# The first turn beside the experts in another order: the router's selection amid the scores, the fourth chunk's weights loaded ahead of the routing weights

## The edit

Only the order of the first turn and of SyncE's queue changes, and one wait. SyncE loads the gate and up weights of chunk 3 first, and only then waits for the router's weights to store them; this holds for the experts by themselves as well. VectorE selects amid the maxima of the first pair and normalises at the head of the turn. ScalarE copies the tokens one half of the scores earlier, takes the exponentials before the turn, and has its sweeps, SiLUs and saves in another order. TensorE transposes the weights right behind chunk 0 and spreads the chunks otherwise over the scores. The scores of token tile 2 (`nth(s, t) == 2`, first two banks) wait for an earlier save of tile 1, the one that frees their bank.

```diff
@@ Experts.sync
-        router.store_weights(sp)
-        for n in range(OWN, OWN + 2):
-            self.load_weights(sp, n)
         for k in range(CH):
             sp.wait_ge(m.gu_done, b * CH + (k + 1))
             if k + BUFS < CH:
                 self.load_gu(sp, k + BUFS)
             if BUFS <= k + 1 < CH:
                 self.load_d(sp, k + 1)
+            if k == 0:
+                router.store_weights(sp)
+                for n in range(OWN, OWN + 2):
+                    self.load_weights(sp, n)
@@ scores, TensorE
+                    elif u % 2 == 0 and nth(s, t) == 2 and u < 4:
+                        pe.wait_ge(m.R_ready, b * (NS * 4) + (2 + 4 + u // 2 + 1))
@@ first turn, TensorE
                         scores(other[0], coming, 0)
                         up(at)
-                        up(at + 1)
-                        scores(other[0], coming, 1)
-                        down(at)
-                        scores(other[1], coming, 0)
-                        up(at + 2)
-                        down(at + 1)
-                        down(at + 2)
                         if beside:
                             router.transpose(pe, ident)
+                        up(at + 1)
+                        down(at)
+                        scores(other[0], coming, 1)
+                        up(at + 2)
+                        scores(other[1], coming, 0)
+                        down(at + 1)
                         up(at + 3)
                         scores(other[1], coming, 1)
+                        down(at + 2)
@@ ScalarE, before the turn
-                    if beside and (t, half) == (0, 1):
+                    if beside and (t, half) == (0, 0):
                         router.keep_tokens(act)
+                    if beside and (t, half) == (1, 0):
+                        router.exponentials(act)
@@ first turn, ScalarE
+                        chunk(at)
                         sweep(pair, 1, s, 0)
-                        chunk(at)
-                        router.exponentials(act)
                         sweep(pair, 1, s, 1)
                         save_scores(other[0], coming, 0)
+                        sweep(pair, 2, s, 0)
+                        chunk(at + 1)
                         save_scores(other[0], coming, 1)
-                        chunk(at + 1)
-                        sweep(pair, 2, s, 0)
                         sweep(pair, 2, s, 1)
                         chunk(at + 2)
+                        sweep(pair, 3, s, 0)
                         save_scores(other[1], coming, 0)
-                        sweep(pair, 3, s, 0)
+                        sweep(pair, 3, s, 1)
                         chunk(at + 3)
-                        sweep(pair, 3, s, 1)
                         save_scores(other[1], coming, 1)
@@ VectorE, before the turn
+                    if beside and (t, half) == (1, 0):
+                        router.select(dve)
@@ first turn, VectorE
+                        router.normalise(dve)
                         first_sums(pair, s, 0)
                         first_sums(pair, s, 1)
+                        coming_maxima(coming, other, 0)
                         update(pair, 0)
-                        coming_maxima(coming, other, 0)
-                        router.select(dve)
+                        chunk(at)
                         coming_maxima(coming, other, 1)
-                        chunk(at)
                         sums(1, 0)
                         sums(1, 1)
                         coming_maxima(coming, other, 2)
+                        update(pair, 1)
                         coming_maxima(coming, other, 3)
-                        update(pair, 1)
-                        router.normalise(dve)
+                        sums(2, 0)
                         chunk(at + 1)
-                        sums(2, 0)
+                        router.keep_transposed(dve)
+                        sums(2, 1)
+                        update(pair, 2)
                         coming_maxima(coming, other, 4)
-                        sums(2, 1)
+                        coming_maxima(coming, other, 5)
                         chunk(at + 2)
-                        coming_maxima(coming, other, 5)
-                        update(pair, 2)
-                        router.keep_transposed(dve)
                         sums(3, 0)
                         sums(3, 1)
                         coming_maxima(coming, other, 6)
+                        coming_maxima(coming, other, 7)
                         chunk(at + 3)
-                        coming_maxima(coming, other, 7)
                         update(pair, 3)
```

## The computation

```
for _ in range(3):
    scores = einsum('bhsd,hnd->bhsn', xi, K) * beta
    w = entmax15(scores); xi = einsum('bhsn,hnd->bhsd', w, V)
```

```
probs = softmax(t @ gate_w.T); topv, topi = top_k(probs, 6)
cw[token, topi] = topv / sum(topv)
out = x + sum_e cw_e * (silu(t @ eg_e.T) * (t @ eu_e.T)) @ ed_e.T + shared
```

## Baseline

| | |
|---|---|
| runs | 2223.22, 2223.49, 2225.11 us, median 2223.49 |
| profiled execution, its time and its span | 2224.24 us, 2222.4 us |
| PE, PEld busy | 1917.9 us (86%), 1534.6 us (69%) |
| DVE, ACT, POOL busy | 1394.5 us (63%), 1043.9 us (47%), 694.9 us (31%) |
| mean granted TensorE clock | 0.953 of full speed |

### Profiler output for the unedited kernel

How to read it: one execution, slowest core, us unless ns; L and a number is a source line. 1 busy time by engine, 2 the same in 40 slices (tenths; PEclk the granted TensorE clock), 3 DMA queues, 4 the chain that set the end, 5 groups by cost and what they waited for, 6 DMA issues and landing times. The chain is left out here.

```text
span 2222.4 us, 33012 instructions
## 1 busy us (share of the span) xinstructions
PE 1917.9 (86%) x9338; PEld 1534.6 (69%) x9338; DVE 1394.5 (63%) x3745; ACT 1043.9 (47%) x2455; POOL 694.9 (31%) x1056
## 2 busy tenths in 40 slices
PE   5675479999799898998789988999879998999898
PEld 4554467777577776777677776777657776777777
DVE  4789955443699975443789994442679995544211
ACT  2475544442476544441457653443356753444111
POOL 0344423330244323330233431332133341433022
PEclk9877789999899999999999999999999999999999
DMA  2222211101222302100032212110123221110164
GB/s 97 88 72 96 90 61 47 35 22 44 74 84 88 104 28 75 42 28 22 35 113 100 85 60 76 35 35 8 45 91 100 84 93 62 36 35 22 43 213 156
DMA packets 75842, 151.22 MB, mean 68 GB/s; under 512 B 9328, under 2 KB 36720, under 8 KB 75696
## 3 DMA queue, kind: packets, MB, share of 16 engines
q1 hardware_dynamic: 65328, 139.04, 19.2%
q10 hardware_dynamic: 10368, 10.49, 1.5%
HBM read 134.16 MB, written 15.34 MB: 67 GB/s over the span
## 5 line engine op out<-in xcount | busy, mean ns | idle before, releaser
L537 PE MATMUL bank<-tT_hi,wgu 128*128 128x512 f32 x800 | 293.6, 428 | 47.4 <-DMA wgu<-wgu_split 34.8
L1167 DVE BATCH_NORM_STATS2 bn_True<-r_True 128x6 f32<-128x512 f32 x432 | 269.5, 693 | 39.3 <-ACT r_True L1031 39.0
L835 POOL TENSOR_SCALAR r_True<-R_True,tau_True 128x256 f32<-128x256 f32 x432 | 197.1, 475 | 197.3 <-DVE tau_True L1194 197.3
L1425 POOL TENSOR_SCALAR prob_rest<-prob_rest,rinv_rest 128x128 f32<-128x128 f32 x192 | 136.7, 727 | 317.1 <-DVE rinv_rest L1601 317.1
L520 POOL TENSOR_TENSOR act_g<-act_g,cwB 128x512 f32<-128x512 f32 x88 | 112.1, 1274 | 377.8 <-ACT act_g L555 377.8
L1031 ACT ACTIVATE r_True<-R_True,neg_tau_True 128x256 f32<-128x256 f32 x432 | 179.3, 497 | 84.7 <-DVE tau_True L1194 84.7
L537 PEld LDWEIGHTS bank<-tT_hi,wgu 128*128 128x128 f32 x800 | 155.7, 195 | 87.6 <-DMA wgu<-wgu_split 36.1
L1020 ACT ACTIVATE R_True<-bank,one_less_max_True 128x256 f32<-128x256 f32 x288 | 111.9, 470 | 192.4 <-DVE one_less_max_True L1147 192.4
L888 PE MATMUL bank<-fold_G,wT_True 128*128 128x256 f32 x768 | 176.1, 382 | 26.2 <-ACT R_True L1020 17.0
L547 PE MATMUL bank<-wd,hidden 128*128 128x256 f32 x800 | 188.8, 380 | 5.3 <-DVE hidden L563 5.3
L888 PEld LDWEIGHTS bank<-fold_G,wT_True 128*128 128x128 f32 x768 | 143.2, 190 | 52.0 <-ACT R_True L1020 22.2
(11 more groups left out here) (254 smaller groups left out, 3990.9 us busy)
## 6 DMA issues: line engine op xcount, KB each, us to landing
wgu<-wgu_split SPq DMA_DIRECT2D x100, 512.0 KB, 3.5
wqkv_rest<-in_wqkv SPq DMA_DIRECT2D x45, 384.0 KB, 3.0
wgu_split<-parts SPq DMA_DIRECT2D x25, 512.0 KB, 2.9
wd<-in_wd SPq DMA_DIRECT2D x100, 128.0 KB, 3.5
cwB<-cw_dram SPq DMA_DIRECT2D x32, 256.0 KB, 3.9
whole<-in_wgu SPq DMA_DIRECT2D x25, 256.0 KB, 3.3
wo_rest<-in_wo ACTq DMA_DIRECT2D x3, 2048.0 KB, 10.7
wqkv_first<-in_wqkv SPq DMA_DIRECT2D x15, 384.0 KB, 3.1
```

Of the source, the lines that this page charges most:

```text
L537: last = pe.matmul(self.ps[bank[which]][:, :], self.wgu[:, n % BUFS, w, which, c, :], t[:, c, :], start=(i == 0), stop=(i == len(terms) - 1))
L835: last = pool.tensor_scalar(r[:, i, j, e, :], R[:, pair[i], j, e, :], BIG, tau[:, i, 2 * j + e:2 * j + e + 1], ALU.min, ALU.max)
L1167: dve.bn_stats(bn[:, k % 2, i, j, :], r[:, i, j, :, :].rearrange("p e n -> p n e")).then_inc(m.stats_done, 1)
L1425: pool.tensor_scalar(prob[:, t, 0:w], prob[:, t, 0:w], rinv[:, t:t + 1], 1.0, ALU.mult, ALU.mult).then_inc(m.prob_ready, 1)
```

## A guess before measuring

VectorE's waits in the first turn, behind a late weight load, were taken as the bound. Waits 45.3 + selection 6.0 - new waits 6.3 + last stage 5.3 = 50.3 us less: 2173 us, range 2165 to 2181.

## Timing with the edit

Run time went down by 2.5%.

The changed kernel takes 2167.43 us at the median (2164.98 to 2169.72), the kernel before 2223.88: 56.5 us less, ratio 0.9745 (95% interval 0.9728 to 0.9762). Forecast were 2173 us and 50.3 us less. The profiled execution took 2168.89 us with a span of 2167.0 us.

The account below looks back on a forecast made before the run.

Parts of the forecast that it names:

- What bounds the turn: First turn: whatever keeps VectorE waiting counts in full; waits of 16.3, 14.5 and 14.5 us, together 45.3, go.
- The load moved: SyncE, first turn: chunk 3's weights leave ahead of the store; TensorE's 10.6 us and VectorE's 11.5 us waits go.
- the load's term: Last stage, experts by themselves: chunk 3's load leaves right behind chunk 0; gain 4.0 + 1.3 = 5.3 us.
- Through ScalarE's order: First turn: late weights delay chunk 3's SiLU, half the last sweep stands behind it, and VectorE waits 11.48 us.
- The selection: VectorE: 2.0 us leave each first turn, hidden in a 1.93 us wait for scores; 6.0 us over three passes.
- What comes back: First turn: new waits of 1.8 us per pass, plus 0.3 for TensorE's later handover; 6.3 us in all.
- The relaxed wait: TensorE, first turn: the scores of tile 2 start without their 1.86 us wait; no separate gain in the sum.
- Table loads: ScalarE: two of three per pass go; the one left takes 1.28 us, between chunk 0's matmuls and its SiLU.
- only the wait for the weights goes: Rival: new waits eat the other gains; 40 us gained, 2183.5, or about 2190; chance 0.20 shared with another rival.
- the wait moves on: Rival: chunk 4's load, behind the store, comes late; 18 us back, 2191; chance 0.20 shared with another rival.
- The slower case: Rival: TensorE's clock stays at its lower level through the first turn; 31 us slower, 2254; chance 0.04.

Follow-up runs that it names:

- The order alone: Changed kernel with SyncE's queue put back as it was before the change: 2174.41 us, ratio 0.9770.
- the load alone: Kernel before with only SyncE's queue changed, chunk 3's weights ahead of the router's store in loop and last stage: 2190.88 us, ratio 0.9837.

## Review

### Why the prediction was right, and where it was not

**What bounds the turn** was right: VectorE's waits of the first turn, taken whole, were the gain. 45.3 us of waits and 6.0 us of selection were forecast to go, with 5.4 us of new waits in the turn: 45.9 us net, and 50.2 went.

**The load moved** was the step that failed in its cause. I gave the stall to SyncE's order and took the new order as a carrier of small things. The order alone brings 51.3 of the 56.5 us, the load alone 34.9; the 56.5 us of both together are far less than the sum. In the new order what frees chunk 3's load is mainly the early copy of `cwT`, shown by the kernel in which only that copy is late and 28 us are lost. I had even written that this copy would come 13 us earlier, and used it only for chunk 4. The total didn't suffer, since both edits are in the changed kernel and the stall was counted once. In the last stage, where no order changed, the load's term was right: 5.3 forecast, 5.2 measured.

**Through ScalarE's order** named one link of two: with ScalarE's cut, 5.1 us came back of three waits of 11.5, and VectorE waited 8.9 us for the next maxima.

**The selection** was right in place and roughly in size: hidden where it went, 3.4 us with its companions when put back. My later expectation that it counts in the old order too was wrong (3 us less, not 6 to 8): there a wait for a SiLU takes it up.

**What comes back** was sized too high: 1.8 + 0.3 us per pass forecast, 0.7 in the turn and 0.5 in the next measured. Chunk 2 ran 4.5 us instead of 5.3 and TensorE's lag hardly reached VectorE. This term alone is some 3 us of the 5 that the forecast fell short of the profiled executions' 55.35.

**The relaxed wait** I costed at nothing beyond its 1.86 us of TensorE time; it is worth 6.5 us, most of it because the clock fell behind that wait in two passes of three. The kernel before had the same 5.41 us in its second and third pass, and the prediction took its matmul times from the first alone.

**Luck** has a part in how near the total came. The fifth turns took 2.5 us more, which nothing had forecast and which come and go; the stretches between the parts took 3.0 us less.

**Table loads**: the row without a drain was the right one to take; the single load now lies in a wait of its engine, so neither price would have shown in the time. By the 2.66 us of the Trainium skill (ScalarE: Activation LUTs, What ACT_TABLE_LOAD costs), an estimate, the load at 550.46 would end at 553.12, ahead of the SiLU at 554.19.

**Rivals**: "only the wait for the weights goes" (2183.5) and "the wait moves on" describe the load without the order, 2190.88, not this kernel. The slower case, the clock low through the whole turn, didn't come: the granted clock of the turn rose from 0.85 to 0.96. The Trainium skill (TensorE: Matmul & The Clock Gate, Part 1) puts the lower level after idling, and the rows agree; the same idle time ended at either level, though.

### What to carry to other kernels

When a transfer stands in a queue behind a wait, ask what makes that wait long before moving the transfer: here an order that brings a 0.67 us copy on another engine earlier, with the transposes ahead of it, made the move nearly needless in the loop, and the two gains did not add. A wait that the profile puts down to one engine can have a second link right behind it in the waiter's own order; cut the first alone and see what is left. Weigh short idle times of TensorE by where they stand: 1.86 us cost 0.4 us in one pass and 2.4 us in the others.

### What the runs showed of the hardware

The clock after an idle time of one length is not one value. After 1.86 us of idling 16 matmuls took 3.72 or 5.41 us; after 2.16 us half a chunk took 1.7 or 2.9 us; after 6.59 us a chunk took 5.3 us instead of 3.0, after 3.21 us 4.5. The changed kernel had the slow half chunk in two passes of three in one execution and in one of three in another. A ScalarE table load issued behind a finished activation ran at once while the engine waited for its next input, 1.28 us, and nothing followed it but that wait.
